# Two image blocks on 8 cores: order of loads, splits of norms and products, and three moves between engines

## The chip, the cores and the metric

One Trainium2 chip, 8 cores. Every core runs the same program on two images of the batch of 16 and holds all weights. The time is device time in microseconds of the slowest core, and the time of a kernel is the median of several executions.

## The reference

All arrays are float32, x is 16 images of 256 channels on 32 x 32 pixels. Two blocks, each added to its input:

```python
x = x + L0(gn(x))        # gn: 32 groups of 8 channels, no affine
x = x + L1(gn(x))
# L0: q, k, v are 1x1 convolutions with bias
A = f_v @ f_k.T          # 256 x 256 per image
L0 = conv1x1(A @ f_q / HW, W_r) + b_r
# L1
t = layer_norm_over_channels(fmap) * g_norm
q, k, v = (dwconv3x3(conv1x1(t, w1), w_dw) for each)   # 8 heads of 32
q = softmax(q, over the head's channels) * SCALE
k = softmax(k, over the pixels)
out = silu(q @ (k.T @ v))
L1 = layer_norm_over_channels(conv1x1(out, w_out)) * g_out
```

## The kernel before

A core works on both images (n = 0, 1) in one program; every engine's instructions stand in a list written out by hand, and semaphores join them. An image is 2 chunks of 128 channels (c) by 1024 pixels; a round r is a chunk and a half of the pixels (`ROUNDS` = (0,0), (1,0), (0,1), (1,1)), or, where pixels are on partitions, two blocks of 128 pixels. Each image has four PSUM banks, and `FILL_ORDER` says which product fills which bank in which turn; a product waits until its bank's last content is read out (`emptied`).

SyncE issues the loads in one queue: image 0's two chunks of x, the small parameters, the four middle weights (`wmid`), image 1's x, the convolution weights, the output weights. At the end it issues eight stores in a fixed order, (image, round) = (0,0), (1,0), (0,1), (1,1), (0,2), (1,2), (0,3), (1,3).

Block one is reorganised: the weights are joined first (`setup_vr_product`, `setup_z_product`, `setup_bias`), x is transposed (`g_transpose(0, n, r)`, read out by `gT_out`, which subtracts the group means), and its Gram matrix is formed (`gram_matrix`, `gram_transpose`). `z_scale` and `wvr_scale` put the group norm's scale into the joined weights; `gz_products` and `m_products` make of them one 256 x 256 matrix that `attend` applies. The group norm's `rstd` is a power -0.5 on GpSimd (`gn_pow`), and GpSimd also does the layer norms' (`ln_pow`), four pixel blocks at a time.

Block two transposes the normed image, takes the layer norm over channels (`ln_stats`, `ln_aggr`, `ln_bias`, `layer_norm`), transposes it back as a high and a low part (`xln_transpose`) and multiplies with the high and low convolution weights (`conv`). The six chunks q0, q1, k0, k1, v0, v1 then go through a 3 x 3 depthwise convolution. v1's is on TensorE, with diagonal matrices of the nine taps in a high and a low part (`diagonals` on GpSimd, `diagonals_lo` on VectorE). The other five are sums of nine scaled, shifted planes: the centre is written by ScalarE (`centre`), some taps are multiplied by ScalarE (`product`) into one of six buffers and added by an accumulating DMA that GpSimd issues (`add_product`, 28 in all, 512 KB each; two adds on one chunk run one after the other), and VectorE does the rest (`depthwise`, one instruction per tap, which waits for all adds on its chunk). k's last tap is `k_last_tap` and `k_max`. `ADD_ORDER` gives the buffers.

q is transposed (`q_transpose`), shifted by its maximum (`q_shift`), exponentiated (`q_exp` on ScalarE), summed, inverted and multiplied (`q_sum`, all on VectorE), and transposed back (`q_back`, `q_out`). k is exponentiated (`k_exp`) and transposed, v is transposed (`v_transpose`), `context(n, c)` is their product, `attention(n, r)` applies it, `silu` follows, `out_conv(n, r)` multiplies with the output weights, which `wout_centre` has made free of their mean. Its rows are normed (`ln_stats`, `ln_aggr`, `ln_pow`, `out_norm`), transposed back (`yn_transpose`), and `result` adds them to x, which is stored.

## Time and profile before

| | |
|---|---|
| median of 3 executions | 201.52 us (201.34 to 202.3) |
| the profiled execution | 202.02 us, span of its slowest core (core 3) 200.3 us |
| spans of the 8 cores | 195.8 to 200.3 us |
| TensorE, matmul | 171.8 us busy (86%), 872 instructions |
| VectorE | 155.4 us (78%), 310 |
| ScalarE | 120.2 us (60%), 185 |
| GpSimd | 52.2 us (26%), 69 |
| chain that ended last, by engine | TensorE 50%, DMA 24%, VectorE 10%, ScalarE 8% |

All rows below are of core 3. PE is TensorE's matmuls and PEld its weight loads, DVE is VectorE, ACT ScalarE, POOL GpSimd and SP SyncE; a trailing q is an engine's own queue. PEclk is the granted clock of TensorE, 1.0 for 2.4 GHz and 0.5 for 1.2. L with a number is a line of the kernel. A float32 matrix product shows as two records.

### The profile page before, as it was taken

How to read it: one execution, taken by the hardware profiler on the slowest of the kernel's cores; microseconds unless marked ns; L12 is line 12 of the kernel's file. 1: busy time of each engine (PE TensorE's matmuls, PEld its weight loads, DVE VectorE, ACT ScalarE, POOL GpSimd, SP SyncE). 2: the span in 40 equal slices, each digit the busy share in tenths (PEclk: the TensorE clock that was granted, in tenths of full speed). 3: DMA queues.
4: the chain of work that ended last, by engine and by line, in shares of the span. 5: the costliest groups of instructions: out<-in, count | busy, mean ns of one | idle time of the engine just before them, and what ended most of it. 6: DMA issues, size and time to landing. Idle time of an engine off the chain costs nothing.

```text
span 200.3 us, 2748 instructions; the slowest of 8 cores (195.8 to 200.3 us)
## 1 busy us (share of the span) xinstructions
PE 171.8 (86%) x872; PEld 138.7 (69%) x872; DVE 155.4 (78%) x310; ACT 120.2 (60%) x185; POOL 52.2 (26%) x69
## 2 busy tenths in 40 slices
PE   0589999999999999824999999999997990999950
PEld 0478899479864788614887777888894890976840
DVE  1454795775799389999999966999899919975691
ACT  2002570009324899999799974999798891256240
POOL 8710731001221104653223340332230110022220
PEclk9999999999999999995899999999999997599995
DMA  7893000000000005699999899999994550000047
GB/s 203 217 302 124 2 3 0 0 0 0 3 0 0 5 2 105 118 186 192 195 188 191 170 189 197 182 189 173 193 189 79 105 105 0 3 2 0 0 170 249
DMA packets 6349, 21.18 MB, mean 106 GB/s; under 512 B 832, under 2 KB 832, under 8 KB 6208
## 3 DMA queue, kind: packets, MB, share of 16 engines
q0 software_dynamic: 4032, 14.68, 38.9%
q1 hardware_dynamic: 2304, 6.33, 10.6%
q8 instruction: 7, 0.11, 0.2%
q14 instruction: 6, 0.05, 0.1%
HBM read 4.23 MB, written 2.10 MB: 32 GB/s over the span
## 4 chain that ended last, share of the span: by engine, by line
PE 50%; DMA 24%; DVE 10%; ACT 8%; issue 4%; SPq 1%; DVEq 0%; POOL 0%; ACTq 0%; POOLq 0%
DMA plane_t<-tap_product 11%; PE bank L1417 7%; PE bank L1458 7%; PE bank L1264 6%; PE bank L1442 6%; PE bank L1352 5%; DMA plane_g<-tap_product 5%; DMA wmid<-in_w_mid 5%; PE bank L1534 3%; DVE plane_q L641 3%; DVE plane_t L641 3%; PE bank L1512 3%; DMA plane_q<-tap_product 2%; DVE x L703 2%; ACT tap_product L1046 2%
## 5 line engine op out<-in xcount | busy, mean ns | idle before, releaser
L641 DVE SCALAR_TENSOR_TENSOR plane_q<-pad_q,params,plane_q 128x1024 f32<-128x1024 f32 x25 | 31.1, 1278 | 4.6 <-DMA plane_q<-tap_product 4.3
L1264 PE MATMUL bank<-ident,plane_t 128*128 128x128 f32 x64 | 10.7, 311 | 12.0 <-ACT plane_t L979 7.4
L307 POOL TENSOR_TENSOR ln_rstd<-ln_var,minus_half 128x4 f32<-128x4 f32 x8 | 10.1, 1256 | 40.3 <-DVE ln_var L587 40.3
L641 DVE SCALAR_TENSOR_TENSOR plane_g<-pad_k,params,plane_g 128x1024 f32<-128x1024 f32 x15 | 19.1, 1277 | 0.9 <-DMA plane_g<-tap_product 0.9
L1442 PE MATMUL bank<-plane_h_f32r,convT_hi 128*128 128x512 f32 x48 | 19.7, 410 | 0.0
L1442 PE MATMUL bank<-plane_h_f32r,convT_lo 128*128 128x512 f32 x48 | 19.0, 396 | 0.0
L1442 PE MATMUL bank<-plane_l_f32r,convT_hi 128*128 128x512 f32 x48 | 19.0, 395 | 0.0
L1264 PEld LDWEIGHTS bank<-ident,plane_t 128*128 128x128 f32 x64 | 8.8, 163 | 14.1 <-ACT plane_t L979 8.0
L358 POOL DMA_DIRECT2D plane_g<-tap_product x13 | 12.3, 944 | 21.3 <-DMA plane_g<-tap_product 18.2
L1458 PE MATMUL bank<-pad_hi_v,diag_hi_v 128*128 128x512 f32 x36 | 15.0, 418 | 0.0
L577 DVE BATCH_NORM_STATS2 ln_stats<-bank 128x6 f32<-128x256 f32 x32 | 11.7, 418 | 4.0 <-PE bank L1534 3.5
L1046 ACT ACTIVATE tap_product<-pad_k,params 128x1024 f32<-128x1024 f32 x13 | 14.9, 1152 | 0.0
L1458 PE MATMUL bank<-pad_lo_v,diag_hi_v 128*128 128x512 f32 x36 | 14.7, 407 | 0.0
L1458 PE MATMUL bank<-pad_hi_v,diag_lo_v 128*128 128x512 f32 x36 | 14.6, 407 | 0.0
L1534 PE MATMUL bank<-woutT,plane_t 128*128 128x256 f32 x64 | 14.3, 379 | 0.0
L1417 PE MATMUL bank<-plane_g,wmid 128*128 128x512 f32 x32 | 14.3, 593 | 0.0
L1534 PEld LDWEIGHTS bank<-woutT,plane_t 128*128 128x128 f32 x64 | 12.1, 190 | 2.5 <-issue 0.9
L462 DVE BATCH_NORM_STATS2 gn_stats<-x 128x6 f32<-128x512 f32 x12 | 8.0, 684 | 7.4 <-DMA x<-in_x 7.4
L641 DVE SCALAR_TENSOR_TENSOR plane_t<-pad_v,params,plane_t 128x1024 f32<-128x1024 f32 x8 | 10.2, 1281 | 4.5 <-DMA plane_t<-tap_product 4.4
L358 POOL DMA_DIRECT2D plane_t<-tap_product x8 | 7.3, 910 | 21.7 <-DMA plane_t<-tap_product 21.7
L896 ACT ACTIVATE wmid<-bank 128x128 f32<-128x128 f32 (+1 forms) x6 | 1.8, 305 | 18.2 <-PE bank L1352 18.1
L301 POOL TENSOR_TENSOR gn_rstd<-gn_var,minus_half 128x2 f32<-128x2 f32 x4 | 2.8, 708 | 37.3 <-DVE gn_var L499 37.3
(150 smaller groups left out, 426.9 us busy)
## 6 DMA issues: line engine op xcount, KB each, us to landing
plane_g<-tap_product POOLq DMA_DIRECT2D x13, 512.0 KB, 5.1
plane_t<-tap_product POOLq DMA_DIRECT2D x8, 512.0 KB, 5.0
plane_q<-tap_product POOLq DMA_DIRECT2D x7, 512.0 KB, 5.1
x<-in_x SPq DMA_DIRECT2D x4, 512.0 KB, 8.8
result<-x SPq DMA_DIRECT2D x8, 256.0 KB, 3.1
wmid<-in_w_mid SPq DMA_DIRECT2D x1, 1028.0 KB, 10.4
conv_raw<-in_w_conv SPq DMA_DIRECT2D x1, 768.0 KB, 14.5
woutT<-in_w_outT SPq DMA_DIRECT2D x1, 256.0 KB, 14.6
```

Of the source, the lines that this page charges most:

```text
L307: nc.gpsimd.tensor_tensor(ln[i][n]["rstd"][:, blocks], ln[i][n]["var"][:, blocks], minus_half[:, blocks], ALU.pow).then_inc(done[n][f"ln_r ...
L358: nc.gpsimd.dma_start(out=dw[n][name], in_=tap_product[j % N_ADD_BUF][:], accum_op=ALU.add).then_inc(done[n]["added_" + name], 16)
L462: nc.vector.bn_stats(gn[i][n]["stats"][:, c, h, :], half(xs[n], c, h)).then_inc(done[n][f"gn_stats{i}"], 1)
L577: nc.vector.bn_stats(ln[i][n]["stats"][:, 2 * r + k, :], bank[:, k * C:(k + 1) * C]).then_inc(done[n][f"ln_stats{i}"], 1)
L641: nc.vector.scalar_tensor_tensor(acc, seen, taps[:, COLUMN[name], tap:tap + 1], acc, ALU.mult, ALU.add).then_inc(done[n]["tap_" + name], 1)
L1046: nc.scalar.activation(rows3(tap_product[buf][:]), pad[name][:, tap // 3:tap // 3 + H, tap % 3:tap % 3 + W], ACT.Copy, scale=taps[:, COLUM ...
L1264: return nc.tensor.transpose(dst, src, ident[:])
L1352: last = mm(bank[:, c * P:C], gT[n][:, k, c * P:(c + 1) * P], gT[n][:, k, c * P:C], start=k == 0, stop=k == BLK - 1)
L1417: last = mm(bank[:], mT[n][:, k, c * P:(c + 1) * P], half(plane_g[n], k, h), start=k == 0, stop=k == CC - 1)
L1442: last = mm(bank[:], w[:, k, col:col + P], half(v, k, h), start=i == 0, stop=i == len(parts) - 1)
L1458: last = mm(bank[:], w[name][:, tap, :], v[name][:, rows, dx:dx + W], start=tap == 0 and i == 0, stop=tap == TAPS - 1 and i == 2)
L1534: last = mm(bank[:, k * C:(k + 1) * C], s[n][:, c, (2 * r + k) * P:(2 * r + k + 1) * P], woutT[:, c, :], start=c == 0, stop=c == CC - 1)
```

## The change

- The parameters and the middle weights are loaded first, then image 0, image 1 and the rest. TensorE begins with `setup_z_product(0)` and `setup_vr_product`.
- The low diagonals of v1 are made on GpSimd from taps whose low part VectorE computes once (`tap_parts`), not by VectorE out of the high diagonals.
- Layer norms go by pairs of pixel blocks, not by fours: `ln_aggr`, `ln_pow`, `ln_bias`.
- `q_sum` ends with the reciprocal, and the multiplication is `q_mul` on GpSimd, for both images. (`q_mul` is defined on VectorE as well and not called there.)
- `out_conv` is split by the chunk of attention that it reads, chunk 1 first. The output's layer norm takes its variance from sums of squares that ScalarE makes (`out_squares_of`, `out_variance`) in place of VectorE's `ln_stats` and `ln_aggr`; the weights are free of their mean.
- `krec` is made per chunk (`k_reciprocal`), and `wout_centre` comes much later in VectorE's list.
- `ADD_ORDER`, `FILL_ORDER` and the lists of all engines are put in another order. The stores keep theirs, and the number of adds and of taps on each engine is the same.

```diff
-ADD_ORDER = [(0, "q1", 0), (0, "k0", 0), (0, "k1", 0), (0, "k0", 1), (0, "v0", 0), (0, "v0", 1), (0, "k1", 1),
-             (0, "v0", 2), (0, "k1", 2), (0, "v0", 3), (1, "q1", 0), (1, "q0", 0), (1, "q1", 1), (1, "q0", 1),
-             (1, "q1", 2), (1, "k0", 0), (1, "k0", 1), (1, "q0", 2), (1, "k1", 0), (1, "k0", 2), (1, "k1", 1),
-             (1, "k1", 2), (1, "k0", 3), (1, "v0", 0), (1, "k1", 3), (1, "v0", 1), (1, "v0", 2), (1, "v0", 3)]
+ADD_ORDER = [(0, "k0", 0), (0, "q1", 0), (0, "k0", 1), (0, "v0", 0), (0, "k1", 0), (0, "v0", 1), (0, "k1", 1),
+             (0, "v0", 2), (0, "k1", 2), (1, "q0", 0), (0, "v0", 3), (1, "q0", 1), (1, "q1", 0), (1, "q0", 2),
+             (1, "q1", 1), (1, "q1", 2), (1, "k0", 0), (1, "k0", 1), (1, "k0", 2), (1, "k1", 0), (1, "k1", 1),
+             (1, "k0", 3), (1, "v0", 0), (1, "k1", 2), (1, "k1", 3), (1, "v0", 2), (1, "v0", 1), (1, "v0", 3)]
...
 
-            load(0)
             sp.dma_start(params[:], small).then_inc(small_in, 16)
             sp.dma_start(wmid[:].rearrange("p a b c -> p (a b c)"), w_mid).then_inc(wmid_in, 16)
+            load(0)
             load(1)
...
-            def ln_pow(i, n, h):
+            def q_mul(n, h):
                 blocks = slice(h * HB, (h + 1) * HB)
-                pool.wait_ge(done[n][f"ln_eps{i}"], h + 1)
+                pool.wait_ge(done[n]["qrec"], h + 1)
+                nc.gpsimd.tensor_tensor(qT[n][:, blocks, :].rearrange("p b (h d) -> p b h d", d=DH), qT[n][:, blocks, :].rearrange("p b (h d) -> p b h d", d=DH),
+                                        qrec[n][:, blocks, :].unsqueeze(3).broadcast_to([P, HB, HEADS, DH]),
+                                        ALU.mult).then_inc(done[n]["qmul"], 1)
+
+            def ln_pow(i, n, r):
+                blocks = slice(2 * r, 2 * r + 2)
+                pool.wait_ge(done[n][f"ln_eps{i}"], r + 1)
...
+            def diagonals_lo(name, dy):
+
+                pool.wait_ge(ident_ready, 1)
+                pool.wait_ge(taps_split, 2 * len(DIAG_CHUNKS))
+                for tap in range(3 * dy, 3 * dy + 3):
+                    w = taps_lo[:, DIAG_CHUNKS.index(name), tap:tap + 1]
+                    nc.gpsimd.tensor_scalar(diag_lo[name][:, tap, :], ident[:], w, None, ALU.mult).then_inc(diag_ready, 1)
...
             add_product(1, "k1", 0)
             add_product(1, "k0", 2)
             add_product(1, "k1", 1)
+            q_mul(0, 0)
             add_product(1, "k0", 3)
             add_product(1, "k1", 2)
             add_product(1, "v0", 0)
+            q_mul(0, 1)
             add_product(1, "k1", 3)
             add_product(1, "v0", 1)
             add_product(1, "v0", 2)
             add_product(1, "v0", 3)
+            q_mul(1, 0)
+            q_mul(1, 1)
             ln_pow(1, 0, 0)
             ln_pow(1, 0, 1)
+            ln_pow(1, 0, 2)
+            ln_pow(1, 0, 3)
             ln_pow(1, 1, 0)
             ln_pow(1, 1, 1)
+            ln_pow(1, 1, 2)
+            ln_pow(1, 1, 3)
 
 
         @block.vector
...
-            def diagonals_lo(name, dy):
-                row = DIAG_CHUNKS.index(name) * 3 + dy
+            def tap_parts():
+
                 dve.wait_ge(small_in, 16)
-                dve.wait_ge(diag_rounded, 3 * row + 3)
-                for tap in range(3 * dy, 3 * dy + 3):
-                    w = taps[:, COLUMN[name], tap:tap + 1]
-                    nc.vector.scalar_tensor_tensor(diag_lo[name][:, tap, :], ident[:], w,
-                                                   diag_hi[name][:, tap, :].bitcast(F32),
-                                                   ALU.mult, ALU.subtract).then_inc(diag_ready, 1)
-
+                for i, name in enumerate(DIAG_CHUNKS):
+                    nc.vector.tensor_scalar(taps_hi[:, i, :], taps[:, COLUMN[name], 0:TAPS], 1.0, None, ALU.mult).then_inc(taps_split, 1)
+                dve.wait_ge(taps_split, len(DIAG_CHUNKS))
+                for i, name in enumerate(DIAG_CHUNKS):
+                    nc.vector.tensor_tensor(taps_lo[:, i, :], taps[:, COLUMN[name], 0:TAPS], taps_hi[:, i, :].bitcast(F32),
+                                            ALU.subtract).then_inc(taps_split, 1)
 
...
+            def out_variance(n, r):
+                blocks = slice(2 * r, 2 * r + 2)
+                dve.wait_ge(done[n]["out_squares"], 2 * (r + 1))
+                nc.vector.tensor_scalar(ln[1][n]["var"][:, blocks], out_squares[n][:, blocks], 1.0 / C, EPS, ALU.mult,
+                                        ALU.add).then_inc(done[n]["ln_eps1"], 1)
...
+            def q_mul(n, h):
+                blocks = slice(h * HB, (h + 1) * HB)
                 dve.wait_ge(done[n]["qrec"], h + 1)
                 nc.vector.tensor_tensor(heads(qT[n][:, blocks, :]), heads(qT[n][:, blocks, :]),
                                         qrec[n][:, blocks, :].unsqueeze(3).broadcast_to([P, HB, HEADS, DH]),
                                         ALU.mult).then_inc(done[n]["qmul"], 1)
...
+            def k_reciprocal(n, c):
+                dve.wait_ge(done[n]["kexp"], c + 1)
+                nc.vector.reciprocal(krec[n][:, c:c + 1], ksum[n][:, c:c + 1]).then_inc(done[n]["krec"], 1)
+
             def context_out(n, c):
-                if c == 0:
-                    dve.wait_ge(done[n]["kexp"], CC)
-                    nc.vector.reciprocal(krec[n][:], ksum[n][:]).then_inc(done[n]["krec"], 1)
...
+            tap_parts()
             gn_stats(0, 0, 0)
             gn_stats(0, 0, 1)
             gn_stats(0, 0, 2)
             gn_stats(0, 0, 3)
             gn_aggr(0, 0)
+            gn_stats(0, 1, 0)
+            gT_out(0, 0)
+            gT_out(0, 3)
             gT_out(0, 1)
-            diagonals_lo("v1", 0)
-            diagonals_lo("v1", 1)
-            gT_out(0, 3)
-            gn_stats(0, 1, 0)
+            gn_stats(0, 1, 1)
+            gn_stats(0, 1, 2)
+            gn_stats(0, 1, 3)
+            gn_aggr(0, 1)
             gn_deviation(0, 0)
             gT_out(0, 2)
-            gT_out(0, 0)
+            conv_weights_lo(0)
+            setup_columns()
             gn_variance(0, 0)
-            gn_stats(0, 1, 1)
+            conv_weights_lo(1)
             gn_bias(0, 0)
-            gn_stats(0, 1, 2)
-            setup_columns()
-            gn_stats(0, 1, 3)
...
             depthwise(1, "k1", 2)
             q_shift(1, 2)
             k_max(1, 1)
             q_shift(1, 3)
+            q_sum(1, 0)
+            q_sum(1, 1)
             depthwise(1, "v0", 0)
+            k_reciprocal(1, 0)
             depthwise(1, "v0", 1)
             depthwise(1, "v0", 2)
             depthwise(1, "v0", 3)
...
+            def out_squares_of(n, r):
+
+                bank, b, turn = slot(n, "out", r)
+                act.wait_ge(filled[n][b], turn + 1)
+                for k in range(2):
+                    blk = 2 * r + k
+                    nc.scalar.activation(yT[n][:, blk, :], bank[:, k * C:(k + 1) * C], ACT.Square,
+                                         accum_out=out_squares[n][:, blk:blk + 1]).then_inc(done[n]["out_squares"], 1)
...
+            k_exp(1, 0)
+            silu(0, 3)
             silu(0, 2)
-            silu(0, 3)
-            k_last_tap(1, 1)
             silu(0, 1)
             silu(0, 0)
-            k_exp(1, 0)
+            k_last_tap(1, 1)
+            q_exp(1, 0)
             k_exp(1, 1)
-            q_exp(1, 0)
...
-            def out_conv(n, r):
+            def out_conv(n, r, c):
+
                 bank, b, turn = slot(n, "out", r)
-                pe.wait_ge(wout_centred, 3 * CC)
-                pe.wait_ge(emptied[n][b], turn)
-                for r_in in (2 * (r // 2), 2 * (r // 2) + 1):
-                    _, b_in, turn_in = slot(n, "att", r_in)
-                    pe.wait_ge(emptied[n][b_in], turn_in + 1)
+                first, last_c = CC - 1, 0
+                if c == first:
+                    pe.wait_ge(wout_centred, 3 * CC)
+                    pe.wait_ge(emptied[n][b], turn)
+                _, b_in, turn_in = slot(n, "att", ROUNDS.index((c, r // 2)))
+                pe.wait_ge(emptied[n][b_in], turn_in + 1)
                 for k in range(2):
-                    for c in range(CC):
-                        last = mm(bank[:, k * C:(k + 1) * C], s[n][:, c, (2 * r + k) * P:(2 * r + k + 1) * P], woutT[:, c, :],
-                                  start=c == 0, stop=c == CC - 1)
-                last.then_inc(filled[n][b], 1)
+                    last = mm(bank[:, k * C:(k + 1) * C], s[n][:, c, (2 * r + k) * P:(2 * r + k + 1) * P], woutT[:, c, :],
+                              start=c == first and k == 0, stop=c == last_c and k == 1)
...
+            setup_z_product(0)
+            setup_vr_product(0)
+            setup_vr_product(1)
+            g_transpose(0, 0, 0)
             g_transpose(0, 0, 1)
             gn_row(0)
-            g_transpose(0, 0, 0)
             g_transpose(0, 0, 3)
...
-            conv(0, "v1", 1)
+            depthwise(0, "v1", 1, (0,))
             xln_transpose(1, 0)
             xln_transpose(1, 1)
+            depthwise(0, "v1", 1, (1,))
+            depthwise(0, "v1", 0, (0,))
...
-            v_transpose(1, "v1", 1)
+            out_conv(0, 0, 0)
+            q_back(1, 1)
+            q_back(1, 0)
+            context(1, 1)
+            q_back(1, 3)
             v_transpose(1, "v0", 1)
             v_transpose(1, "v0", 0)
-            context(1, 1)
+            q_back(1, 2)
+            attention(1, 1)
             context(1, 0)
-            q_back(1, 0)
-            q_back(1, 2)
-            q_back(1, 3)
```

## Rows read from the trace of the kernel before

**Rows 1.** The page, part 2: the row of the DMA engines, 40 slices.

```profile
DMA  7893000000000005699999899999994550000047
```

**Rows 2.** The chain that ended last, front: start us, us, what.

```profile
2.17 10.41 DMA wmid<-in_w_mid
...
12.63 3.78 PE bank L1270 x8
...
28.86 1.98 PE bank L1386 x8
...
34.94 6.89 PE bank L1417 x16
```

**Rows 3.** The timeline, front and one context product: start us, us, what, idle before.

```profile
6.68 1.08 PE L1264 MATMUL bank<-ident,x 128*128 128x128 f32 x4 [6.68 <-DMA x<-in_x]
...
14.98 0.69 DVE L462 BATCH_NORM_STATS2 gn_stats<-x 128x6 f32<-128x512 f32 x1 [2.15 <-DMA x<-in_x]
...
147.83 1.95 PE L1512 MATMUL bank<-plane_g,plane_l_f 128*128 128x128 f32 x16
```

**Rows 4.** The chain that ended last, from the last adds of v0 on.

```profile
140.22 7.06 DMA plane_t<-tap_product
...
147.81 6.56 DMA plane_t<-tap_product
...
154.90 4.54 DMA plane_t<-tap_product
...
159.97 4.58 DMA plane_t<-tap_product
...
169.96 1.94 PE bank L1264 x8
171.90 5.06 PE bank L1512 x32
...
178.91 3.60 PE bank L1523 x8
182.51 6.92 PE bank L1534 x32
```

**Rows 5.** The timeline of GpSimd: two powers and one add.

```profile
78.73 1.99 POOL L307 TENSOR_TENSOR ln_rstd<-ln_var,minus_half 128x4 f32<-128x4 f32 x1 [2.12 <-DVE ln_var L587]
...
137.22 0.86 POOL L358 DMA_DIRECT2D plane_g<-tap_product  x1 [2.78 <-DMA plane_g<-tap_product]
...
179.07 1.03 POOL L307 TENSOR_TENSOR ln_rstd<-ln_var,minus_half 128x4 f32<-128x4 f32 x1 [18.25 <-DVE ln_var L587]
```

**Rows 6.** Groups by line, GpSimd and VectorE: shapes, count, busy us, mean ns, idle.

```profile
L320 POOL TENSOR_SCALAR diag_hi_v<-ident,params 128x128 fp32r<-128x128 f32 x9 | 5.5, 625 | 1.2 <-DMA params<-in_small 1.2
...
L312 POOL MEMSET pad_k<- 128x1156 f32 x2 | 2.1, 1058 | 0.0
...
L641 DVE SCALAR_TENSOR_TENSOR plane_t<-pad_v,params,plane_t 128x1024 f32<-128x1024 f32 x8 | 10.2, 1281 | 4.5 <-DMA plane_t<-tap_product 4.4
...
L525 DVE TENSOR_TENSOR plane_t<-bank,tap_product 128x512 f32<-128x512 f32 x8 | 5.4, 685 | 1.8 <-ACT tap_product L896 1.8
...
L684 DVE TENSOR_TENSOR plane_h_f<-plane_h_f,qrec 128x1024 f32<-128x1024 f32 x4 | 4.9, 1224 | 0.1
...
L679 DVE TENSOR_REDUCE qsum<-plane_h_f 128x32 f32<-128x1024 f32 x4 | 4.8, 1211 | 0.0
```

**Rows 7.** Busy us by stretch: stretch, us, PE, PEld, DVE, ACT, POOL, PEclk, DMA, GB/s.

```profile
118.00:122.00 4.00, 4.00 (x18) 3.19 (x17) 0.20 (x3) 1.17 (x2) 1.49 (x2) 1.00 1.04 193
160.20:164.57 4.37, 4.37 (x31) 4.04 (x31) 0.01 (x2) 4.10 (x9) 0.62 (x1) 1.00 0.63 120
170.00:177.00 7.00, 7.00 (x42) 7.00 (x43) 5.96 (x9) 1.08 (x2) 0.00 (x0) 0.65 0.01 2
```

**Rows 8.** The stores: their issue in the timeline, and the last busy stretch.

```profile
192.20 4.63 SPq L256 DMA_DIRECT2D result<-x  x8
...
198.00:199.00 1.00, 0.00 (x0) 0.00 (x0) 0.00 (x0) 0.00 (x0) 0.00 (x0) 0.50 0.95 318
```

623 lines of the change are left out of this document (322 added, 301 removed), and 27 rows, old and new, of the table FILL_ORDER.

## The prediction

> **What bounds the kernel now.** I read the page first: TensorE has the most busy time, 86%, and the DMA row shows a full plateau over the middle of the span [rows 1]. Shares of a whole span don't say which one holds a stage, so the chain of work that ended last comes next. It has four stages.
>
> Stage one, to about 65 us, is TensorE behind the weights. The chain waits for the middle weights until 12.6 us, because the first image's input (two transfers of 512 KB) stands ahead of them in the queue, and from there it is TensorE work back to back [rows 2]. The first products run slowly: eight records in 3.78 us, 0.47 each [rows 2], where the later ones of this width start every 0.22 us (6.92 us for 32) [rows 4].
>
> Stage two, about 75 to 150 us, is the 28 accumulating transfers of tap products, 512 KB each, on full DMA engines [rows 1]. Stage three is the last four of them, on image 1's chunk v0: each waits for the one before, so they are a chain of 7.06, 6.56, 4.54 and 4.58 us that ends at 164.55 [rows 4]. VectorE sits idle for 4.4 us before that [rows 7], then does four taps of 1.28 us [rows 6] until 169.8.
>
> Stage four is TensorE's tail: transposes of v0, both context products, four transposes back of q, four attention products, 32 output records, until 189.43 [rows 4]. For the first part of it the granted clock is at 1.2 GHz, since TensorE has stood idle from about 165.4: the mean is 0.65 from 170 to 177 [rows 7]. After 189.43 come the norms, and the first store is issued at 192.20, the last data move at about 199 [rows 8].
>
> **The sum's base.** The profiled execution took 202.02 us (span 200.3, the rest lies around it), 0.5 above the median of 201.52. I make the sum on the profiled execution and carry the difference over to the median.
>
> **The change, part by part.**
>
> *Weights first.* Parameters and middle weights (1.06 MB) now stand where image 0's 1.05 MB stood, and the other way round. So I take the weights to land where the second input transfer did (6.6 us, TensorE's first transposes) and the input where the weights did (12.6) [rows 2, 3]. TensorE does six of its ten setup microseconds while it waits for x, and the transposes after it, at whichever clock. By TensorE's work alone the attend products would start at 34.3 if the clock were as slow as before (22.35 us from 12.59 to 34.94, less 3.78 and 1.26 of products, plus 3.5 of transposes and 0.9 of the mean row), and at about 31.9 if it were at full speed by 12.6. But there is a second limit: VectorE now takes the first statistics of image 1, whose input landed at 14.98 [rows 3] and still does, ahead of the four subtractions that feed the Gram matrix. From 15.7 I add, by 0.7 for a subtraction [rows 6] or a statistic [rows 3]: three subtractions 2.1, three statistics 2.1, aggregate, deviation 1.1, a subtraction 0.7, the low half of a weight 1.0, setup columns 1.2, the variance: 23.9; GpSimd's power 0.75, and on ScalarE the scaled z, Gram, scaled weights, mean row, Gram, normalise and transposed Gram, 3.8: 28.5. TensorE's next step, the product at 28.86 before [rows 2], starts at 28.6. So the gain of stage one is 0.3 to 0.5, I take -0.5. Bounds: -3 (the TensorE sum) and +1.5 (a subtraction more behind the wait for image 1).
>
> *Low diagonals* on GpSimd: nine instructions of 0.6 (the high ones' duration [rows 6]) = 5.4 us, in gaps of an engine that is 26% busy, instead of nine of 0.34 on VectorE in stage one, which TensorE holds: 0. If GpSimd delayed image 0's power, it would show in stage one, +0.6 at most.
>
> *Norms in pairs.* Eight powers for layer norm become sixteen, each about 0.7 to 1.0 alone, and there are more small VectorE instructions of 0.17. Image 0's rows lie under TensorE's work. Image 1's lie beside the adds, and each power stands in GpSimd's queue in front of an add. Order and lateness of the first adds: the first is for k0, behind three copies, a centre and two normalisations on ScalarE, and I count its issue at 76.8 (75.5 before), the second at 79.2 (80.7), the third at 81.9 (82.5). Even: 0, bounds -1.5 and +1.5.
>
> *Mid-phase order.* TensorE's depthwise products move into a gap of 5 us in front of image 1's transposes. The DMA engines carry the same 28 transfers, so while they are full nothing ends earlier: 0. If they are not, the order of adds decides, within the bounds just given.
>
> *The q softmax's multiplication on GpSimd.* Four instructions on 128x1024, 1.22 each on VectorE [rows 6], which leave it. On GpSimd the trace has none like it. From below: a MEMSET of 1156 elements takes 1.06 us, so 0.95 for 1024. From above: a multiplication of 128 elements takes 0.6 [rows 6], of which a MEMSET's fixed 0.1 is not per element; the rest eight times is 4.1, and 4.8 if all of it scales. Nearest in length is the first, nearest in kind the second; it has two input tensors, so I take 2.4, twice VectorE's. The first, for image 0, stands in front of the add issued at 137.22, whose queue was free from 134.4 [rows 5]: 2.4 fits in 2.8, and 4.8 would push it by 2.0. The second stands in front of an add for k1 at 145.22, which had waited anyway. I count +0.5 for the chain of adds. Image 1's two now run beside VectorE's last four taps.
> Does GpSimd hold VectorE up? The rows show the other direction: the same power takes 1.03 us at 179 and 1.99 at 78.7, where VectorE runs a tap with two inputs in SBUF [rows 5]. That VectorE waits for GpSimd isn't shown. The bounds are 0 and one whole instruction, and two where both fall behind the first tap; I take +1.2, half of one.
> The Trainium skill, "SBUF — State Buffer", section "Who interferes with whom", says that a VectorE instruction with two SBUF inputs and a GpSimd instruction that reads SBUF contend for a shared port pair, and that whichever starts first keeps it for its whole length. The doubled power agrees with it. By that rule one multiplication that comes first would stop a tap for its full length, 2.4 instead of 1.2, and the time would be 200.2; the first rival is the same mechanism at its dear end. "GPSIMD Engine Reference", section 3.1, has 4497 ns for a two-tensor add of 2048 elements, an estimate of 2.2 us for 1024, by which the sum would stay the same within 0.2.
>
> *VectorE before the last taps.* It now also sums image 1's exponentials (1.21 + 0.35 twice, 3.1 us) in the idle 4.4 [rows 7]. The output weights' centring (1.8 us, from stage one) lies in mid-phase, where VectorE has another idle stretch of 3.8 at 118 to 122 [rows 7], and two multiplications of 1.22 leave. But image 1's second exponential now comes behind the other softmax's on ScalarE, and k's last tap behind four silus: table load at 158.1, ends 159.4, q exponential 160.5, k's 161.8, q's 162.9, VectorE's sums until 164.6. That is just where the last add lands. With everything a little late I take +1.0 for the first tap; bounds 0 and +3.
>
> *TensorE's tail.* From 169.96 to 189.43 it had 19.5 us. Context of chunk 1, three of the four transposes back and one attention product no longer need v0 and go before it. What is left, at full clock: transposes 0.9, one transpose back 0.45, attention 0.9, context 1.95, attention 3 x 0.9, output 6.92, in all 13.8. With 1.0 for a clock that is still down at the start (about half of what it cost before: 1.94 against 0.9, 5.06 against twice the 1.95 of a context product at full clock [rows 3, 4]) it is 14.8: -4.7, bounds -5.7 and -3.5.
>
> *Output product split, squares on ScalarE.* Each half of an output product needs one attention chunk, so it starts earlier; with TensorE dense to 189.4 that is in the sum above. VectorE drops 16 statistics of 0.4 and 16 aggregates; ScalarE gets 16 squares of 0.4 with an accumulator read of 0.2 each. After the last output product the chain is squares 1.1, variance 0.2, power 0.7, norm 0.9, transposes, result: results end about 4.9 us after it, 6.7 before. But the stores keep their order and the first one is chunk 0's first half of image 0, whose transpose is now fourth after that product: first store 2.8 us after it, as before (192.20 - 189.43). Eight stores of 256 KB then take 8.1 us to the end of the span, on full engines [rows 8]. So this gain is lost: 0, bounds -1.5 and +0.5. Reloading ScalarE's function table for squares would cost 1.28 each, not expected.
>
> Sum: -0.5 + 0.5 + 1.2 + 1.0 - 4.7 = -2.5. Profiled 199.5; median 201.5 - 2.5 = 199.0.
>
> **Rivals.**
> - *GpSimd's multiplication is dear and stops VectorE.* With 1.5 more for the adds and 3.6 for the taps over 2.4 us of length, it eats the 2.5 at about 3.6 us per instruction, and decides from there. At 4.8: the add at 137.22 slips 2.0 instead of 0.5, and the last taps wait a whole instruction, 4.8 instead of 1.2. -2.5 + 1.5 + 3.6 = +2.6: 204.1, slower. For it: the 128-element multiplication [rows 6] and the doubled power [rows 5]. Against: a MEMSET streams nine times as many elements in 1.06 [rows 6].
> - *VectorE, or ScalarE's exponentials, are late for the last taps*, so that they start 3 late rather than 1: -0.5, 201.0, no change.
> - *No hold and a clock that stays up.* TensorE has work in the idle 5 us, and the multiplications end before the taps: -2.5 - 1.2 - 1.0 = -4.7, 196.8. With it goes an input that lands early enough for stage one to gain 2, 197.0.
> - *The change doesn't do what it says in front:* transfers share the engines, weights land at 8.7 and x after 12.6, while everything of image 0 now waits for x and for image 1's statistics. +1.5 instead of -0.5: 201.0; with the second rival 203.
>
> **How the numbers follow.** The forecast, 197.6 to 200.4, has 0.44; the first rival 0.15; late engines 0.15; no hold and high clock 0.18; late front 0.08. The range for 8 in 10 reaches from 195.5 (no hold, and the tail's better bound) to 203.0, leaving out half of the first rival and the far end of stage one's bound. Faster by over 0.5% (under 200.5; 0.5% is about what this measurement can tell from no change) 0.62, within 0.18, slower 0.20.
>
> **What would show it.** Stage one: first product near 7 us, the input's last landing near 12.6, the gz products within 0.5 of 28.6. Mid-phase: 28 adds, the last landing within 2 us of 164.5. Multiplication: four GpSimd instructions between 0.95 and 4.8, and taps for v0 longer than 1.28 or with a gap if it holds VectorE. Tail: context of chunk 1 ahead of v0's transposes, 13.8 to 15.5 us from v0's transposes to the last output record. End: first store about 2.8 us after it, 8.1 more to the end. It is wrong if the chain in front doesn't run over TensorE, if the adds lose their plateau, or if the tables are reloaded.

## The result, and the profile after

The changed kernel took 202.89 us (median of 7 executions, 200.9 to 204.0), beside 200.95 for the kernel before (7 executions, 200.12 to 202.3). The ratio is 1.010, with a 95% interval from 1.006 to 1.014: slower by about 1%, where 199.0 was forecast. Two later comparisons of the same two kernels, on other chips, gave 1.002 (0.997 to 1.006) and 1.006 (1.003 to 1.010). Medians are of all executions, but ratios and mean spans, here and below, leave out the slow ones (mostly those in which the cores of one die took longer at a lower clock); the profiled executions of e0 and e5 are such, so e5's column below is only a rough guide.

The page after, of its slowest core (core 1): the busy times, and the clock and DMA rows over 40 slices [rows 1].

```profile
span 201.2 us, 2764 instructions; the slowest of 8 cores (196.0 to 201.2 us)
PE 171.5 (85%) x872; PEld 135.6 (67%) x872; DVE 150.4 (75%) x284; ACT 124.5 (62%) x214; POOL 69.7 (35%) x90
...
PEclk9999975999999999999999999999999999879997
DMA  5992000000000000969999999999998450000048
...
PE 42%; DVE 30%; issue 9%; DMA 8%; POOL 6%; ACT 2%; DVEq 0%; ACTq 0%; POOLq 0%
```

Two things stand out. VectorE is less busy in all (150.4 us against 155.4) but has 30% of the chain instead of 10%, and DMA, which is mostly the adds, 8% instead of 24%. And the clock row has a dip in the sixth and seventh slice, 25 to 35 us, where the kernel before had none.

The chain of waits of the same core, from 28.7 us and at its end [rows 2, 4]:

```profile
28.70 3.77 PE bank L1450 x8
...
37.69 6.90 PE bank L1481 x16
...
164.58 1.14 DVE qsum L716
166.09 1.09 DVE qsum L716
167.56 1.61 DVE plane_t L678
169.24 2.79 DVE plane_t L678
172.06 1.30 DVE plane_t L678
173.38 1.30 DVE plane_t L678
174.81 2.79 PE bank L1328 x12
177.60 1.18 PE bank L1588 x2
178.78 1.78 PE bank L1577 x16
180.56 2.58 PE bank L1588 x6
183.14 5.18 PE bank L1600 x24
```

The product at 28.70 (`gz_products`) took 3.77 us, not the 1.98 of before [rows 2]. VectorE goes from the q sums to the last taps without a pause, and the four taps take 7.2 us. The tail behind them is short, as wanted.

One core is a poor witness here: the eight run the same program and differ by 5 us. So I read the same marks on all eight cores of a profiled execution, and took their means, for both kernels and all experiments:

```
start of, us           before  after | e12    e4    e6    e5    e3    e7    e8    e9
gz_products, image 0     27.3   28.4 | 28.5  27.0  28.1  29.7  28.5  28.6  26.6  28.2
attend, image 0          33.2   35.0 | 34.5  32.9  34.0  36.2  35.2  36.0  32.5  34.3
conv, image 0            63.6   64.7 | 64.2  62.5  63.7  65.8  65.9  65.7  62.1  63.9
first add                74.0   76.7 | 76.2  74.5  75.7  77.8  77.9  77.7  74.2  76.0
last add                158.4  159.7 |159.4 157.7 159.1 161.2 161.0 160.9 157.4 159.0
v0's last four taps     162.9  165.2 |164.7 163.2 164.4 166.4 165.6 166.2 162.0 164.6
their end               168.2  172.4 |171.9 170.3 171.6 173.5 170.8 173.4 169.0 171.8
end of output products  187.5  187.2 |186.8 185.9 186.4 188.4 186.8 188.5 184.3 191.4
end of the span         198.3  197.9 |197.6 196.4 197.2 199.1 197.1 197.1 193.0 202.4
```

(e12 is the changed kernel again.) In these two executions the mean core got 0.3 us shorter: 1.1 lost up to the convolutions, 1.7 more to the first add, 1.4 regained in the chain of adds, 0.9 lost before the last taps, 1.9 in them, 4.5 won in the tail. Over more executions the mean span grew, from 199.7 to 199.9 us on one chip (16 and 7 executions) and from 196.8 to 198.0 on another (16 and 11). The time is that of the slowest core, which stood 3.3 above the mean here, and 2.0 before; over the executions of the two later chips it was 2.3 for both kernels on the one, and 1.8 against 1.6 on the other.

### The profile page after: what moved, and what is told of

It reads as the page before. It is cut to its first block, busy times and chain, and to the rows that moved or that the text cites. A ratio compares the mean times of both kernels' runs of the same rounds, so it can differ in the third digit from the quotient of the medians.

```text
span 201.2 us, 2764 instructions; the slowest of 8 cores (196.0 to 201.2 us)
## 1 busy us (share of the span) xinstructions
PE 171.5 (85%) x872; PEld 135.6 (67%) x872; DVE 150.4 (75%) x284; ACT 124.5 (62%) x214; POOL 69.7 (35%) x90
## 4 chain that ended last, share of the span: by engine, by line
PE 42%; DVE 30%; issue 9%; DMA 8%; POOL 6%; ACT 2%; DVEq 0%; ACTq 0%; POOLq 0%
PE bank L1506 10%; DVE plane_q L678 9%; DMA plane_q<-tap_product 8%; PE bank L1481 7%; PE bank L1328 6%; DVE plane_g L678 5%; DVE plane_t L678 4%; PE bank L1600 3%; PE bank L1523 3%; PE bank L1450 3%; PE bank L1416 3%; POOL diag_hi_v L329 2%; DVE qsum L716 2%; PE bank L1588 2%; PE bank L1462 2%
## 5 line engine op out<-in xcount | busy, mean ns | idle before, releaser
L678 DVE SCALAR_TENSOR_TENSOR plane_q<-pad_q,params,plane_q 128x1024 f32<-128x1024 f32 x25 | 35.0, 1413 | 1.4 <-DMA plane_q<-tap_product 1.3
L316 POOL TENSOR_TENSOR ln_rstd<-ln_var,minus_half 128x2 f32<-128x2 f32 x16 | 13.1, 823 | 23.0 <-DVE ln_var L624 16.1
L375 POOL DMA_DIRECT2D plane_g<-tap_product x13 | 11.6, 892 | 27.2 <-DMA plane_g<-tap_product 16.8
L678 DVE SCALAR_TENSOR_TENSOR plane_g<-pad_k,params,plane_g 128x1024 f32<-128x1024 f32 x15 | 19.2, 1278 | 1.6 <-DMA plane_g<-tap_product 1.6
L303 POOL TENSOR_TENSOR gn_rstd<-gn_var,minus_half 128x2 f32<-128x2 f32 x4 | 3.5, 887 | 39.7 <-DVE gn_var L530 39.7
L1328 PE MATMUL bank<-ident,plane_t 128*128 128x128 f32 x64 | 9.8, 293 | 4.1 <-DVE plane_t L678 2.9
L1506 PEld LDWEIGHTS bank<-plane_h_f32r,convT_hi 128*128 128x128 f32 x48 | 9.0, 188 | 5.5 <-issue 3.8
L1328 PEld LDWEIGHTS bank<-ident,plane_t 128*128 128x128 f32 x64 | 8.0, 151 | 7.0 <-issue 4.6
L678 DVE SCALAR_TENSOR_TENSOR plane_t<-pad_v,params,plane_t 128x1024 f32<-128x1024 f32 x8 | 12.2, 1525 | 0.1
L1416 PE MATMUL bank<-plane_t 128*128 128x256 f32 (+1 forms) x64 | 11.7, 331 | 0.0
```

The costliest lines, as they stand in the source:

```text
L316: nc.gpsimd.tensor_tensor(ln[i][n]["rstd"][:, blocks], ln[i][n]["var"][:, blocks], minus_half[:, blocks], ALU.pow).then_inc(done[n][f"ln_r ...
L375: nc.gpsimd.dma_start(out=dw[n][name], in_=tap_product[j % N_ADD_BUF][:], accum_op=ALU.add).then_inc(done[n]["added_" + name], 16)
L678: nc.vector.scalar_tensor_tensor(acc, seen, taps[:, COLUMN[name], tap:tap + 1], acc, ALU.mult, ALU.add).then_inc(done[n]["tap_" + name], 1)
L1328: return nc.tensor.transpose(dst, src, ident[:])
L1416: last = mm(bank[:, c * P:C], gT[n][:, k, c * P:(c + 1) * P], gT[n][:, k, c * P:C], start=k == 0, stop=k == BLK - 1)
L1506: last = mm(bank[:], w[:, k, col:col + P], half(v, k, h), start=i == 0, stop=i == len(parts) - 1)
```

## Experiments

### The multiplications, one image at a time

```diff
 e1, VectorE's list (image 0; e2 does the same for image 1)
             q_sum(0, 0)
+            q_mul(0, 0)
...
             q_sum(0, 1)
+            q_mul(0, 1)
 GpSimd's list
-            q_mul(0, 0)
...
-            q_mul(0, 1)
 e3, q_mul on GpSimd, all four
-                nc.gpsimd.tensor_tensor(qT[n][:, blocks, :]..., qT[n][:, blocks, :]...,
-                                        qrec[n][:, blocks, :].unsqueeze(3).broadcast_to([P, HB, HEADS, DH]),
+                nc.gpsimd.tensor_tensor(qsum[n][:, blocks, :], qsum[n][:, blocks, :], qrec[n][:, blocks, :],
```

The base of the three, the changed kernel as it is:

> The changed kernel as it is, beside the three edits of it, so that they have a base of their own. Both theories: 1.005 to 1.014 of the kernel before, 202 to 204 us, and cores that differ by 4 to 6 us in one execution.

Measured: 1.0015 (0.997 to 1.006), 204.4 us beside 203.9. The ratio is under the 1.005 to 1.014 that was expected; only the upper end of its interval reaches it.

> Image 0's two multiplications of the q softmax go back to VectorE, right behind their sums; image 1's stay on GpSimd. Theory A (GpSimd's multiplications hold up VectorE, which is what bounds the kernel from 146 us to the last taps): the taps of image 1's q lose 3.4 to 3.9 us of stretch and VectorE gets 2.4 us of multiplication, so the last taps start 1.0 to 1.5 us earlier; and GpSimd's queue is free for the adds. 1.0 to 1.5 us less than the changed kernel. Theory B (the loss comes from stage one, where TensorE's clock falls on some cores): no difference above 0.4 us. Theory C (the chain of adds still bounds the last taps): 0.5 us less at most, by the adds that are issued sooner.

> Image 1's two multiplications go back to VectorE, in the same place, right behind their sums and so ahead of the last four taps; image 0's stay on GpSimd. Theory A: the four taps of v0 go back from 7.2 to 5.3 us, but start 2.4 later: 0 to 0.5 us slower than the changed kernel. Theory B: the full 2.4 us slower would follow if the hold were not real. Theory C: the multiplications run while the last add is still on its way, and the four taps are short again: 1.5 to 2 us less than the changed kernel.

> The multiplication of the q softmax is left out: in its place GpSimd multiplies 128x32 elements, same waits and same signals. This prices the multiplications as they stand in the changed kernel. Theory A: VectorE gets back 3.4 to 3.9 us before the last taps (as far as the adds, which land 0.5 us earlier than VectorE is ready, let it: so 0.5 to 1 us of start) and 2.0 us in them: 2.5 to 3 us less than the changed kernel, below the kernel before. Theory B: under 1 us less. Theory C: 2.0 us less, all of it in the last taps.

Measured, ratio to the kernel before, and mean span over all cores (with its standard error and the number of executions that it rests on):

```
e0  changed kernel               1.002 (0.997 to 1.006)   199.9 us (0.3,  7)
e1  image 0's on VectorE         0.991 (0.985 to 0.996)   197.8    (0.4,  4)
e2  image 1's on VectorE         1.007 (1.003 to 1.012)   200.7    (0.1, 10)
e3  multiplications left out     0.990 (0.984 to 0.996)   197.6    (0.4,  6)
```

Each row below is line by line the same kind of answer (durations of the taps: least, median, most, in ns): of the changed kernel, of e1 (core 1), of e2 (core 5) and of e3 (core 7).

```profile
L678 DVE SCALAR_TENSOR_TENSOR plane_q<-pad_q,params,plane_q x25: 1186/1278/3208, 73.6 to 147.4; 128x1024 f32<-128x1024 f32 x25
...
L678 DVE SCALAR_TENSOR_TENSOR plane_t<-pad_v,params,plane_t x8: 1275/1284/2818, 113.7 to 173.4; 128x1024 f32<-128x1024 f32 x8
```

```profile
L676 DVE SCALAR_TENSOR_TENSOR plane_q<-pad_q,params,plane_q x25: 1270/1277/1286, 74.2 to 147.1; 128x1024 f32<-128x1024 f32 x25
...
L676 DVE SCALAR_TENSOR_TENSOR plane_t<-pad_v,params,plane_t x8: 1276/1282/2817, 114.5 to 173.1; 128x1024 f32<-128x1024 f32 x8
```

```profile
L676 DVE SCALAR_TENSOR_TENSOR plane_q<-pad_q,params,plane_q x25: 1186/1279/3192, 74.9 to 149.1; 128x1024 f32<-128x1024 f32 x25
...
L676 DVE SCALAR_TENSOR_TENSOR plane_t<-pad_v,params,plane_t x8: 1275/1283/1285, 115.0 to 175.8; 128x1024 f32<-128x1024 f32 x8
```

```profile
L677 DVE SCALAR_TENSOR_TENSOR plane_q<-pad_q,params,plane_q x25: 1184/1278/1285, 72.5 to 142.9; 128x1024 f32<-128x1024 f32 x25
...
L677 DVE SCALAR_TENSOR_TENSOR plane_t<-pad_v,params,plane_t x8: 1275/1283/1285, 113.7 to 171.0; 128x1024 f32<-128x1024 f32 x8
```

The long taps come and go with the multiplication beside them and with nothing else: image 0's stretches q's taps, image 1's stretches v0's. And the multiplications themselves, in the changed kernel:

```profile
L309 POOL TENSOR_TENSOR plane_h_f<-plane_h_f,qrec x4: 1907/2518/2883, 137.4 to 168.1; 128x1024 f32<-128x1024 f32 x4
```

The longest tap, 3.21, is a plain 1.28 and 1.93 more, close to one whole multiplication at its shortest (1.91). Over all taps VectorE loses (1413 - 1278 ns) x 25 = 3.4 us beside image 0's and (1525 - 1281) x 8 = 2.0 beside image 1's: 5.4 us of hold for four instructions that had cost it 4.9. The move took no load from VectorE. The Trainium skill, "SBUF — State Buffer", section "Who interferes with whom", calls the port pair that VectorE and GpSimd share an exclusive lock, and says that the order of issue decides who waits. The longest tap agrees with it, with these 1.93 us.

Theory A holds. Image 0's hold lies where VectorE is dense (15.00 busy of 15.07 us from 134.93 on), and undoing it gives 2.1 us by the mean spans and 2.2 by the ratios, but e1 rests on four executions, and the intervals together allow 0.8 to 3.6. That is over the 0.4 and 0.5 that theories B and C allowed. Image 1's costs less on GpSimd (2.0) than on VectorE ahead of the taps (2.4), and e2 is 0.8 slower by the mean spans, 1.2 by the ratios, a little more than the 0 to 0.5 expected. Together they cost 2.3 us by the mean spans and 2.4 by the ratios.

The marks give the sizes with less noise, since they leave out what happens in stage one. From the first convolution to the end of the last taps, on the mean of the eight cores of one profile each, it is 107.7 us in the changed kernel (after and e12) and 107.8 to 107.9 in the edits that leave this stretch alone (e4, e6, e7, e9), 106.5 in e1, 108.5 in e2 and 104.9 in e3: 1.2 less, 0.8 more and 2.8 less, near theory A's 1.0 to 1.5, 0 to 0.5 and 2.5 to 3. The add chain isn't touched by them: first to last add takes 83.0 us in the changed kernel and 83.1 without the multiplications. (e3's output is not the function's, since it leaves them out; it serves as a price only.)

### Stage one: order, loads, and TensorE's clock

Rows of the changed kernel, core 1, from the timeline of TensorE (start, duration, instruction, idle time before it):

```profile
25.17 0.60 PE L1328 MATMUL bank<-ident,x 128*128 128x128 f32 x4
26.49 0.30 PE L1328 MATMUL bank<-ident,wmid 128*128 128x128 f32 x1 [0.72 <-ACT wmid L945]
26.62 1.48 PE L1438 MATMUL bank<-gn_u,z 128*128 128x1 f32 x12
28.70 2.91 PE L1450 MATMUL bank<-tap_product,wmid 128*128 128x257 f32 x6 [0.59 <-ACT wmid L945]
```

TensorE waits twice, 0.72 and 0.59 us, both times for ScalarE's copy of the Gram matrix. The kernel before had no such gap ahead of this product on any core, and ran it in 1.98 us on all eight. Two windows of core 1 and, under them, the same of core 3 (columns: length, the engines' busy times, granted clock, DMA share, GB/s):

```profile
24.00:28.00 4.00, 3.28 (x29) 3.07 (x28) 3.39 (x11) 2.84 (x8) 4.00 (x5) 0.99 0.02 4
28.70:33.00 4.30, 4.30 (x12) 3.46 (x13) 0.97 (x2) 0.00 (x0) 0.00 (x0) 0.50 0.00 0
```

```profile
24.00:28.00 4.00, 3.28 (x30) 3.04 (x28) 3.39 (x11) 2.58 (x8) 4.00 (x5) 1.00 0.00 0
28.70:33.00 4.30, 4.04 (x24) 3.68 (x25) 2.02 (x7) 0.42 (x2) 0.72 (x1) 1.00 0.01 2
```

The same work, the same gaps (0.72 and 0.62 on core 3), 3.28 us of 4 busy on both, and then one core runs at 1.2 GHz and the other at 2.4. VectorE and GpSimd at the head of this stretch:

```profile
23.41 0.15 DVE L530 TENSOR_SCALAR gn_var<-bank 128x2 f32<-128x2 f32 x1
23.49 1.01 DVE L449 SCALAR_TENSOR_TENSOR convT_lo<-conv_raw,params,convT_hi 128x768 fp32r<-128x768 f32 x1
...
23.65 1.42 POOL L303 TENSOR_TENSOR gn_rstd<-gn_var,minus_half 128x2 f32<-128x2 f32 x1 [11.26 <-DVE gn_var L530]
...
25.16 0.91 ACT L989 ACTIVATE tap_product<-z,gn_rstd 128x257 f32<-128x257 f32 x2 [4.22 <-POOL gn_rstd L303]
...
25.98 0.36 ACT L945 ACTIVATE wmid<-bank 128x256 f32<-128x256 f32 x1
```

The power took 1.42 us beside VectorE's two-input instruction (on all eight cores; 0.72 in the kernel before), and ScalarE sat idle for 4.22 us with the Gram matrix's copy standing behind the scaling that waits for this power. Three edits of the changed kernel test it.

```diff
 e4, ScalarE's list
-            z_scale(0)
             gram_out(0, 0)
+            z_scale(0)
+            gram_out(0, 1)
+            gram_t_out(0)
             wvr_scale(0)
             gn_row_out(1)
-            gram_out(0, 1)
             normalise(0, 0, 2)
-            gram_t_out(0)
 VectorE's list
-            conv_weights_lo(1)
             gn_bias(0, 0)
+            conv_weights_lo(1)
```

> The loads stay as changed; only ScalarE's and VectorE's order in stage one is edited: the Gram matrix is read out ahead of the scaling of z and its transpose ahead of the other scalings, and the second low half of a weight comes behind the group norm's bias instead of beside GpSimd's power (which took 1.42 us there, 0.7 elsewhere). Theory F (what the loads won in front is lost in the order of VectorE's and ScalarE's work before the scaled Gram product): that product starts 1.3 to 1.9 us earlier (mean over the cores 26.5 to 27.1 instead of 28.4), TensorE's two gaps of 0.7 and 0.6 us ahead of it shrink, all landmarks behind move by as much, and the mean span over the cores falls by 1.3 to 2 us. Theory D (full DMA engines set the pace of the 28 adds): the first add is earlier and the last is not; under 0.5 us.

Measured: ratio 0.997 (0.995 to 0.999), the mean span 196.5 beside 196.7 of the kernel before on that chip. The changed kernel itself was not run there; against its three ratios, 1.002 to 1.010, e4 is 0.8 to 2.5 us faster, and 1.8 against the middle one. `gz_products` starts at 27.0, 1.4 earlier, the marks from `attend` to the last taps are earlier by 2.0 to 2.2, and the end by 1.5. Theory F holds, and D falls: the last add is 2.0 earlier (1.7 against e12). What ScalarE's order gave and what VectorE's gave was not tried apart. On core 7 the power takes 0.72 and TensorE has no gap:

```profile
25.77 0.60 PE L1328 MATMUL bank<-ident,x 128*128 128x128 f32 x4
26.20 0.27 PE L1328 MATMUL bank<-ident,wmid 128*128 128x128 f32 x1
26.31 1.40 PE L1438 MATMUL bank<-gn_u,z 128*128 128x1 f32 x12
27.57 1.98 PE L1450 MATMUL bank<-tap_product,wmid 128*128 128x257 f32 x8
```

```diff
 e5, SyncE's list
+            load(0)
             sp.dma_start(params[:], small).then_inc(small_in, 16)
             sp.dma_start(wmid[:]..., w_mid).then_inc(wmid_in, 16)
-            load(0)
             load(1)
 TensorE's list: the three setup products behind g_transpose(0, 0, 3)
 ScalarE's list: gn_row_out(0) ahead of setup_vr()
```

> The order of the loads is undone, and with it the place of the three setup products on TensorE and of one read-out on ScalarE; all else as changed. Theory L (the loads' new order is what made stage one late): scaled Gram product 1 us earlier, mean span 1 us less. Theory F (it is the order of VectorE's and ScalarE's work, and the loads bring little): the product within 0.5 us of 28.4, the mean span within 0.5 us. If weights first does help, 0.5 to 2 us slower, with TensorE's clock down in the setup products as in the kernel before.

Measured: 1.021 (1.018 to 1.025), against 1.002 to 1.010 of the changed kernel some 2.3 to 4 us slower. `gz_products` starts at 29.7 and the first add at 77.8; on cores 4 to 7 alone they are at 29.3 and 76.9, against 28.3 and 76.3 in the changed kernel. So the new order of the loads, with the products that go with it, is worth 2 us or more within these lists, and theory L falls. With e4 that leaves the order of the other engines' work as what made stage one late.

```diff
 e6, TensorE's list (fill: so many transposes of group_avg into the bank that gz_products fills last)
+            fill(0, 6)
             gram_transpose(0)
             zu_products(0)
+            fill(0, 5)
             gz_products(0)
```

> Eleven transposes that nobody reads, into a free bank, in the two gaps of 0.7 and 0.6 us that TensorE has ahead of the scaled Gram product, which still waits for what it waited for. Theory G (the idle gaps bring the clock down on some cores: three of eight ran that product at half speed, 3.8 instead of 2.0 us): no core has the product above 2.2 us, the mean span falls by about 0.7 us (three of eight cores by 1.8) and the slowest core by up to 1.8. Theory C (the clock falls by itself, whatever TensorE does): no change, or 0.2 slower. Rival: the transposes start late and push the product by up to 1 us.

Measured: 1.005 (1.003 to 1.008), no shorter by the ratio than the changed kernel elsewhere (1.002 to 1.010). What it did to the product is plain, though: 1.97 or 1.98 us on all eight cores. I counted that over all profiles. In the nine that have the two gaps the eight records took from 2.4 to 3.8 us on 30 of 72 cores (21 of 56 without those of e0 and e5), and 1.98 on the rest. In the four edited kernels without gaps (e4, e6, e8, e10), 1.97 to 1.99 on 32 of 32. Theory G holds for the product. `attend` starts at 34.0 instead of 34.5 to 35.0.

What the gaps cost in time is less sure. The only kernel on this chip that is the changed one but for its stores is e7, below; with the 2.1 us that its stores win put back, the changed kernel would have a mean span of about 198.5 and a time of about 202.6 here. That is an estimate. By it e6 wins 0.3 us of mean span and 1.5 of time, since the cores agree better: the slowest of an execution stood 1.3 us above the mean in e6 and 1.4 in e4, against 2.5 in e7 and 2.2 in e5 on the same chip, and on another chip 1.3 and 1.2 in e8 and e10 against 1.8 in e12 and in e9.

### The order of the stores

```diff
 e7, SyncE's list
-            store(0, 0)
-            store(1, 0)
-            store(0, 1)
-            store(1, 1)
-            store(0, 2)
-            store(1, 2)
-            store(0, 3)
-            store(1, 3)
+            store(0, 3)
+            store(0, 1)
+            store(1, 0)
+            store(0, 0)
+            store(1, 1)
+            store(0, 2)
+            store(1, 2)
+            store(1, 3)
```

> The eight stores are issued in the order in which the results come about instead of the old fixed one. As I predicted it, the earlier results are worth nothing because the first store waits for the fourth or fifth result: here the first store is issued 3 to 4 us earlier, and the end of the span goes to about 2.5 us behind the last result (195.9 on the slowest core, which ended at 201.2): 1.5 to 3 us less. Rival: the stores share the engines in any order and the end stays within 0.5 us.

Measured: 1.002 (0.998 to 1.005), against 1.002 to 1.010 of the changed kernel, which was not run on this chip: 0 to 1.6 us less by the ratios. The marks are clearer: from the last output product to the end of the span it is 8.6 us instead of 10.7 on the mean core, 2.1 less. SyncE's queue in the changed kernel (core 1) and here (core 7), whose last output product ended at the same 190.5:

```profile
193.27 4.46 SPq L258 DMA_DIRECT2D result<-x  x8
```

```profile
189.63 6.67 SPq L258 DMA_DIRECT2D result<-x  x8
```

The first store goes out 3.6 us earlier and the last is issued 1.4 earlier, at 196.3 instead of 197.7.

### The tail

```diff
 e9, TensorE's list, image 1 (FILL_ORDER and ScalarE's read-outs to match)
-            q_back(1, 1)
-            q_back(1, 0)
-            context(1, 1)
-            q_back(1, 3)
             v_transpose(1, "v0", 1)
             v_transpose(1, "v0", 0)
-            q_back(1, 2)
-            attention(1, 1)
+            context(1, 1)
             context(1, 0)
+            q_back(1, 1)
+            q_back(1, 0)
+            q_back(1, 3)
+            q_back(1, 2)
+            attention(1, 1)
```

> Only TensorE's order in the tail is undone, with the banks and read-outs that hang on it: v0's transposes first, both context products, then the four transposes back of q, as in the kernel before; the split output product, the squares on ScalarE and all else stay as changed. If the tail's 4.5 us came from work moved ahead of the last taps, the stretch from the last tap to the last output record goes from 15.5 to 18.5 to 19.5 us, and the time rises by 3 to 4. Rival: it came from the split of the output product and from the higher clock; then it rises by under 1.5.

Measured: 1.031 (1.027 to 1.036), 206.3 us against 201.5 of the changed kernel beside it, 4.9 us more. From the last tap to the last output record it is 19.7 us, against 14.9 in e12, 14.8 after and 19.3 before. Timeline of TensorE, the changed kernel (core 1), then e9 (core 3):

```profile
174.81 1.94 PE L1328 MATMUL bank<-ident,plane_t 128*128 128x128 f32 x8 [2.52 <-DVE plane_t L678]
176.55 1.06 PE L1328 MATMUL bank<-ident,plane_h_f 128*128 128x128 f32 x4
177.40 1.38 PE L1588 MATMUL bank<-plane_q,ctx_sb 128*128 128x512 f32 x2
178.62 1.95 PE L1577 MATMUL bank<-plane_g,plane_l_f 128*128 128x128 f32 x16
180.40 2.74 PE L1588 MATMUL bank<-plane_q,ctx_sb 128*128 128x512 f32 x6
```

```profile
172.13 1.94 PE L1328 MATMUL bank<-ident,plane_t 128*128 128x128 f32 x8 [6.16 <-DVE plane_t L678]
173.87 5.62 PE L1577 MATMUL bank<-plane_g,plane_l_f 128*128 128x128 f32 x32
179.32 1.91 PE L1328 MATMUL bank<-ident,plane_h_f 128*128 128x128 f32 x16
181.07 3.60 PE L1588 MATMUL bank<-plane_q,ctx_sb 128*128 128x512 f32 x8
```

Both context products stand behind the taps, at a clock still partly low after 6.16 us of idleness (5.62 us for 32 records, where the changed kernel's 16 took 1.95), and three more groups of transposes. Without the moved order the split and the squares bring nothing in this stretch.

### A version that beats both

e8 is e1, e4 and e7 in one. e10 takes image 1's multiplications from GpSimd too, with the second half's sum and multiplication behind the last taps.

```diff
 e10 beyond e8, VectorE's list (TensorE's q_back(1, 3) and its read-out behind v0's, to match)
             q_sum(1, 0)
-            q_sum(1, 1)
+            q_mul(1, 0)
...
             depthwise(1, "v0", 3)
+            q_sum(1, 1)
+            q_mul(1, 1)
```

> The changed kernel again, as a base for the three kernels beside it and as a third measurement of the change: 1.003 to 1.012 of the kernel before by every theory.

> Three edits of the changed kernel together: the order of ScalarE and VectorE in stage one, image 0's multiplications on VectorE, the stores in the order of the results. If the three causes are separate and lie one behind the other, their gains add: 1.5 to 2 (front), 0.7 to 1.5 (multiplications), 2.1 (stores), in all 4.3 to 5.6 us less than the changed kernel: 0.980 to 0.988 of the kernel before. Rival: the adds, on full DMA engines, take back what the front gives; then 3 us less, 0.993.

> The combined kernel, and beyond it no multiplication on GpSimd at all: image 1's first half is summed and multiplied on VectorE ahead of the last taps, its second half behind them, and TensorE's transpose back of it one place later. Theory A (GpSimd's multiplication stretches two-input taps): the last four taps take 5.2 instead of 7.2 us and start 0.3 us earlier; the tail gets 0 to 1 us longer by the late half. 1 to 2 us less than the combined kernel. Rival: the tail's second half is needed at once, and waits for VectorE 2.8 us: no gain, or 0.5 slower.

Measured: e12 1.006 (1.003 to 1.010), 201.47 us; e8 0.980 (0.976 to 0.983), 196.02 us; e10 0.985 (0.981 to 0.989), 197.17 us. e8 is 5.4 us under the changed kernel and 4.0 under the kernel before, beside which it ran. That is in the 4.3 to 5.6 us that were expected if the three gains add. In e10 the last taps take 5.3 us instead of 7.0, but from their end to the last output record it is 18.2 us instead of 15.4. The hold is cheaper than the late half, as its rival had it.

## Why the prediction was wrong

The direction was wrong: 2.5 us faster was forecast, and the kernel got about 1% slower. What failed first is stage one's term, -0.5, which was read off one core. Step by step, on the mean core:

- **Stage one, -0.5 forecast, +1.1 measured** at the convolutions. This is the largest miss. For core 3 the forecast of 28.6 for the Gram product was nearly met (28.95), and the mean core had it at 28.4, but core 3 was the wrong core to subtract from: it was the latest of the eight. Before, `gz_products` started between 26.0 and 28.9, since the first setup products ran at different clocks (2.0 us on core 5, 3.78 on core 3 [rows 2]). What I counted as won, a clock that is up from the start, the other cores already had in good part. The limit that I named, VectorE's and ScalarE's work ahead of that product, then held on all of them (27.1 to 29.5), and e4 shows that it was the lists' order: 1.4 us at the product and about 1.8 in the time. The bound of +1.5 held it for the mean core.
- **The weights' landing** missed its sign: TensorE's first product was to come near 7 us and came between 7.7 and 9.9, on the mean 8.9. It cost little in the changed kernel, whose first subtraction started at 15.6 on the mean (15.7 forecast). The power behind it took 1.42 us instead of 0.75.
- **The clock in stage one** was not in the sum at all as a loss. The gaps opened before the product went with 0.4 to 1.8 us more for it on 30 of 72 cores (e6, e4). In the profile after, that was 1.8 us on core 1, which became the slowest. My rival of a late front named slow weights, near their 8.7, but put the loss down to x and image 1's statistics, and had a chance of 0.08.
- **The first adds, 0.** The first add came 2.7 us later, 1.7 of it behind the convolutions, and the chain of 28 took 83.0 instead of 84.4: +0.3 in all, near the assumed 0. The lateness itself was forecast: I counted the first add's issue at 76.8, and the mean core had it at 76.7. The further +0.5 for multiplications in GpSimd's queue didn't appear (e3).
- **The multiplication, 2.4 us each:** 1.9 to 2.9, right. **The hold, +1.2 on the last taps:** 1.9. Image 0's hold, 3.4 us on q's taps, I had left out, though VectorE was the bound beside them; undoing it is worth 1.2 us by the marks and 2.1 by the mean spans (e1). The dear rival was right that VectorE stops, and wrong that it needs a dear multiplication.
- **The last taps, +1.0 late:** +0.9, right in size, but image 0's hold stands inside it, which the forecast had not counted.
- **The tail, -4.7:** -4.5, and e9 gives 4.8 between the two orders. The one large gain was sized rightly.
- **Stores, 0:** right, 2.8 us from the last output product to the first store before and after; e7 shows the 2.1 us that lay there.

The steps for the mean core sum to -0.3 in the profiled pair, where the forecast was -2.5: 1.6 from stage one, 0.7 from the hold, and small terms that cancel. The time of the profiled pair rose by 0.9 (202.02 to 202.89), since the slowest core stood 1.2 further above the mean. The medians differ by 1.9, since the profiled execution of before was 1.1 above its later median. The result, 202.89, lay inside the range, at its upper end, but not for the reasons that the range was built on.

Core 3 alone, on which the sum was made, went from 200.3 to 197.8, just the -2.5 of the forecast. That is in part luck: there the convolutions came 0.7 earlier and the last taps 0.7 later than before, the taps took 1.9 more and the tail 5.1 less. Core 1 took its place as the slowest, with a span of 198.4 before and 201.2 after. One more slip changes nothing here: the rival with a high clock gives 197.0 for a stage one that gains 2, where its own terms give 197.5.

What delays the first add behind the convolutions can be read, though no run undid it. The stretch between the two is 12.0 us on every core, and 10.4 before. In both kernels GpSimd waits there for ScalarE's centre of the chunk that is added to first, q1 before and k0 after, and ScalarE reaches k0's later.

Not settled: by how much the mean core lost. It is +0.2 us on one chip and +1.1 on another, against -0.3 in the profiled pair, and there is only one profile of the kernel before to read marks from.

## What to carry to other kernels

Read marks on every core before choosing the one to sum on; an edit that repairs the slowest core's bad luck gives the others nothing, and the time passes to another core. Moving an elementwise instruction from VectorE to GpSimd did not relieve VectorE here, since two-input taps ran beside it and waited; look at what will run beside it first. After reordering what computes the results, reorder the stores with them.

## What the runs showed of the hardware

- Identical work on eight cores, with the same two gaps (0.7 and mostly 0.6 us), left TensorE at 2.4 GHz on most cores and, for all or part of the product, at 1.2 on others, 30 of 72; with the gaps closed, by an earlier read-out or by transposes that nobody reads, on none of 32.
- A higher mean clock is no sign of a shorter time: 0.965 in the changed kernel against 0.935 before on one chip, and still 0.2 us longer on the mean core.
- Four multiplications of 128x1024 on GpSimd held VectorE up for 5.4 us in all, out of 9.8 us that they ran. The sums, which read one tensor, took 1.16 to 1.22 us beside them or alone.
